# First stage written out, x product behind output product, feature one-hots split between VectorE and GpSimd

**Profiler page.** The page is one execution under the profiler, slowest core; times in us unless marked ns, Lnnn a source line. Parts: engine busy times, 40 slices in busy tenths (PEclk is TensorE's granted clock), DMA queues, the critical chain, the costliest instruction groups (busy, mean ns, idle before and its releaser), DMA issues.

```text
span 2924.0 us, 51935 instructions
## 1 busy us (share of the span) xinstructions
PE 2405.2 (82%) x18584; PEld 1913.3 (65%) x18584; DVE 1973.8 (68%) x3870; ACT 1021.2 (35%) x1659; POOL 1318.1 (45%) x1379
## 2 busy tenths in 40 slices
PE   7786777777779999999999955778777877778787
PEld 6675666666668888888777745555555555555554
DVE  8897999999983433343444446677777777777775
ACT  0004666666660000000111124444544445444444
POOL 1382000000006774771000037777777777777750
PEclk9999999999999999999999977899999999999999
DMA  3016555655559998997666634666666666666654
GB/s 84 8 23 156 224 218 222 233 220 218 226 207 348 343 340 291 330 325 277 238 238 238 239 124 133 184 203 199 201 199 208 203 200 200 198 206 202 203 178 124
DMA packets 231496, 614.98 MB, mean 210 GB/s; under 512 B 62908, under 2 KB 160022, under 8 KB 202304
## 3 DMA queue, kind: packets, MB, share of 16 engines
q1 hardware_dynamic: 158832, 403.92, 40.3%
q0 software_dynamic: 58416, 148.17, 16.7%
q10 hardware_dynamic: 14112, 61.02, 5.9%
HBM read 518.02 MB, written 95.80 MB: 210 GB/s over the span
## 4 chain that ended last, share of the span: by engine, by line
PE 48%; ACT 20%; DVE 13%; issue 8%; DMA 3%; POOL 3%; ACTq 3%; DVEq 1%; POOLq 0%; SPq 0%
PE acc L1715 12%; PE pair L1762 7%; ACT r_l L838 6%; PE acc L1728 5%; DVE sc L1271 4%; PE acc L1661 4%; ACT r_zq L782 4%; PE pair L1779 4%; ACT r_l L840 3%; PE psA L1599 3%; POOL r_rows L706 2%; DVE r_rows L1269 2%; ACTq L765 2%; PE pair L1681 1%; PE pair L1798 1%
## 5 line engine op out<-in xcount | busy, mean ns | idle before, releaser
L706 POOL DMA_INDIRECT r_rows<-kv_tab,idx_cur x882 | 835.1, 947 | 274.0 <-issue 272.5
L1715 PE MATMUL acc<-r_zq,r_rows 128*128 128x256 f16 x3920 | 433.3, 273 | 6.3 <-DMA r_rows<-adj 4.4
L1715 PEld LDWEIGHTS acc<-r_zq,r_rows 128*128 128x128 bf16 x3920 | 384.5, 98 | 52.2 <-issue 4.6
L696 POOL DMA_INDIRECT r_oh<-z_tab,src_all x324 | 316.1, 975 | 135.0 <-issue 101.6
L1762 PE MATMUL pair<-r_zq,r_l 128*128 128x128 f32 x1764 | 239.5, 291 | 157.1 <-DVE r_rows L1269 88.2
L1779 PE MATMUL pair<-r_oh,r_w 128*128 128x512 bf16 (+1 forms) x1716 | 363.6, 367 | 0.0
L782 ACT CAST r_zq<-pair 128x784 bf16<-128x784 f32 x392 | 305.6, 836 | 163.9 <-PE pair L1681 163.4
L1762 PEld LDWEIGHTS pair<-r_zq,r_l 128*128 128x128 f32 x1764 | 216.9, 198 | 190.3 <-DVE r_rows L1269 108.0
L688 POOL DMA_DIRECT2D z_tab<-r_zq x49 | 26.4, 539 | 614.6 <-DVE r_zq L1079 614.6
L1836 PE MATMUL acc<-r_rows,r_oh 128*128 128x136 f32 x1764 | 228.7, 291 | 87.1 <-DVE r_rows L1283 87.1
L1728 PE MATMUL acc<-r_zq,r_rows 128*128 128x256 f16 x2401 | 293.6, 273 | 1.9 <-DVE r_zq L1079 1.9
(11 more groups left out here) (229 smaller groups left out, 3628.7 us busy)
## 6 DMA issues: line engine op xcount, KB each, us to landing
r_rows<-adj SPq DMA_DIRECT2D x129, 1568.0 KB
adj<-r_zq SPq DMA_DIRECT2D x49, 1568.0 KB, 5.4
r_oh<-adj SPq DMA_DIRECT2D x132, 512.0 KB, 4.3
r_rows<-in_edge_attr ACTq DMA_DIRECT2D x49, 1152.0 KB, 5.7
r_tab<-drow_tab SPq DMA_DIRECT2D x49, 576.0 KB, 4.4
r_rows<-kv_tab,idx_cur POOLq DMA_INDIRECT x882, 3.2
r_rows<-adj SPq DMA_DIRECT2D x12, 640.0 KB, 4.4
kv_tab<-store POOLq DMA_DIRECT2D x49, 128.0 KB, 6.1
```

Source lines behind the costliest of these rows:

```text
L696: pool.indirect_dma_start(zrows[:, n % 2, k, :], None, z_tab[t], bass.IndirectOffsetOnAxis(ap=src_all[:, w, k:k + 1], axis=0)).then_inc(s_ ...
L706: pool.indirect_dma_start(rows[:, w.mod(2), k * D2:(k + 1) * D2], None, kv_tab, bass.IndirectOffsetOnAxis(ap=idx_cur[:, w.mod(2), k:k + 1] ...
L1715: m = mm(acc[:, G % 2, 0:D2], aslot[:, d % 3, s, :], z[:, s, :], start=(s == 0), stop=(s == NW - 1))
```

**Old kernel.**

| what | value |
|---|---|
| time, median of 3 runs | 2927.53 us (2925.74 to 2928.43) |
| the profiled execution: its time, its span | 2925.7 us, 2924.0 us |
| busy over the span: TensorE, VectorE, ScalarE, GpSimd | 82%, 68%, 35%, 45% |
| busy between 600 and 800 us (first stage): TensorE, VectorE, ScalarE, GpSimd | 156.89, 183.33, 136.69, 8.07 us |
| DMA share, 600 to 800 us | 0.60 |
| granted TensorE clock, 600 to 800 us | 1.00 |

**Computes.**

```python
summed = segment_sum(edge_attr, dst, n)          # 128 features of each edge
agg = summed / max(count, 1)
h = concatenate([x, agg], axis=1) @ W1 + b1      # 256 -> 256
h = (h - mu) * rsqrt(var + 1e-05) * gamma + beta
h = where(h >= 0, h, prelu_a * h) @ W2 + b2      # 256 -> 128
x = layernorm(x + h)
# layer 2: three steps of degree-normalised propagation, then @ W.T
# layer 3: attention over the edges (scores clipped to -5..5, exp, weighted sum)
# layer 4: h = x_comb + sum over neighbours of x_comb, with
#          x_comb = concatenate([x, segment_sum(edge_attr @ We + be)]); relu(h @ W1 + b1) @ W2 + b2
```

**Patch.** The loop over windows 4 to 47 of the first stage is written out on every engine but the sync engine. GpSimd makes one-hots 8 to 17 of each window, VectorE 0 to 7. On TensorE the x product (three matmuls that give `hneg` and the sum product) moves from behind block 3 to behind the output product, ahead of block 8; it and the attention stage's last product read the feature sum in `ST` without a copy in `sT`. On ScalarE the two square roots stand ahead of the fourth cast (q = 3), not the fifth, and the first edge load comes earlier.

```diff
@@ -43,6 +43,7 @@
...
 CREDIT = 2
+KD = 8
 L1_STEPS = 3
@@ -157,10 +158,8 @@
...
         tables_ready()
-    with eng.Fori(0, (NW - 5) // 2) as i:
-        for h in range(2):
-            body(W(i, h + 4, 2), W(i, h + 3, 2), W(i, h + 2, 2))
-    body(W(0, NW - 1, 0), W(0, NW - 2, 0), W(0, NW - 3, 0))
+    for v in range(4, NW):
+        body(W(0, v, 0), W(0, v - 1, 0), W(0, v - 2, 0))
     body(None, W(0, NW - 1, 0), W(0, NW - 2, 0))
@@ -488,9 +488,9 @@
...
-        TP1, TC1, MM1, VAR1, H1 = 3 * NW, 3 * NW, NW, 2 * NW, NW
-        TP2, TC2, MM2, VAR2, H2 = 5 * NW, 5 * NW, 3 * NW, 3 * NW, 3 * NW
-        TP3, TC3, MM3, VAR3, H3 = 6 * NW, 7 * NW, 4 * NW, 4 * NW, 4 * NW
+        TP1, TC1, MM1, VAR1, H1 = 3 * NW, 2 * NW, NW, 2 * NW, NW
+        TP2, TC2, MM2, VAR2, H2 = 5 * NW, 4 * NW, 3 * NW, 3 * NW, 3 * NW
+        TP3, TC3, MM3, VAR3, H3 = 6 * NW, 5 * NW, 4 * NW, 4 * NW, 4 * NW
@@ -682,11 +683,16 @@
...
             def usual_case():
-                def store_z(w, G):
-                    pool.wait_ge(s_z, w.v + 1)
-                    pool.sem_inc(s_spare, 1)
-                    pool.dma_start(z_tab[0][bass.ds(w.v * P, P), :], zp[0][:, bass.ds(w.v, 1), :].rearrange("p a d -> p (a d)")).then_inc(s_zst[0], 16)
-                windows(pool, 0, store_z)
+                pool.wait_ge(s_dloc, 1)
+                pool.wait_ge(s_rep, 3)
+                for w in range(NW + 3):
+                    if w < NW:
+                        pool.wait_ge(s_edge, w + 1)
+                        for k in range(KD, K):
+                            nc.gpsimd.tensor_scalar(oh[:, w % 2, k, :], iota_f[:, :], dloc[:, w, k:k + 1], None, ALU.is_equal).then_inc(s_ohp, 1)
+                    if w >= 3:
+                        pool.wait_ge(s_z, w - 2)
+                        pool.dma_start(z_tab[0][(w - 3) * P:(w - 2) * P, :], zp[0][:, w - 3, :]).then_inc(s_zst[0], 16)
                 for n, (t, w) in enumerate(GATHERED):
@@ -750,22 +756,24 @@
...
             nc.scalar.activation(clip[:, :, :], clip[:, :, :], ACT.Sqrt).then_inc(s_sqrt, 1)
-            def copy_tables(half):
-                for n, (table, a, b) in enumerate(TABLE_COPIES):
-                    act.wait_ge(s_ct, half * 4 + n + 1)
-                    at = (half * HALF + a) * CB
-                    copy((comb_t, lo_t)[table][:, at:at + (b - a) * CB], (psA if n % 2 == 0 else acc[:, 0, :])[:, 0:(b - a) * CB]).then_inc(s_ctc, 1)
-            copy_tables(0)
-            act.wait_ge(s_fold, 1)
-            copy(l3_m[:, :], psA[:, 0:D]).then_inc(s_foldc, 1)
-            copy(l3_v[:, :], psA[:, D:2 * D]).then_inc(s_foldc, 1)
-
             def load_edges(w):
...
                               ).then_inc(s_ea[w.mod(2)], 16)
+
+            def copy_tables(half):
+                for n, (table, a, b) in enumerate(TABLE_COPIES):
+                    act.wait_ge(s_ct, half * 4 + n + 1)
+                    at = (half * HALF + a) * CB
+                    copy((comb_t, lo_t)[table][:, at:at + (b - a) * CB], (psA if n % 2 == 0 else acc[:, 0, :])[:, 0:(b - a) * CB]).then_inc(s_ctc, 1)
+            act.wait_ge(s_first, 3)
+            load_edges(W(0, 0, 0))
+            copy_tables(0)
+            act.wait_ge(s_fold, 1)
+            copy(l3_m[:, :], psA[:, 0:D]).then_inc(s_foldc, 1)
+            copy(l3_v[:, :], psA[:, D:2 * D]).then_inc(s_foldc, 1)
@@ -795,11 +803,9 @@
...
                         act.wait_ge(s_edge, e.v + 1 + CREDIT)
-                        copy(sT[:, :], acc[:, e.mod(2), 0:P]).then_inc(s_tc, 1)
                         copy(at_window(ST, e), acc[:, e.mod(2), 0:P]).then_inc(s_tc, 1)
...
                         copy(sT[:, :], at_window(ST, e)).then_inc(s_tc, 1)
-                        act.sem_inc(s_tc, 1)
                 if w is not None:
@@ -808,9 +814,9 @@
...
                         load_edges(w.plus(1))
-                    if f is not None and q == 4:
+                    if f is not None and q == 3:
                         std_of(f.v * 2 + 2)
-                    if e is not None and q == 4:
+                    if e is not None and q == 3:
                         hidden_std(e.v * 2 + 1)
@@ -843,8 +849,11 @@
...
                 act.wait_ge(s_tp, TP2 + w.v + 1)
+                if not root:
+                    copy(xT[:, :], psA[:, 0:P]).then_inc(s_tc, 1)
+                    return
+                copy(sT[:, :], at_window(ST, w)).then_inc(s_spare, 1)
                 copy(xT[:, :], psA[:, 0:P]).then_inc(s_tc, 1)
-                copy(sT[:, :], at_window(ST, w)).then_inc(s_tc, 1)
@@ -1052,8 +1060,8 @@
...
                 return V.tensor_tensor(
-                    oh[:, w.mod(2), :, :], at_window(dloc, w).unsqueeze(2).to_broadcast([P, K, P]),
-                    numbers.unsqueeze(1).to_broadcast([P, K, P]), ALU.is_equal)
+                    oh[:, w.mod(2), 0:KD, :], dloc[:, w.v, 0:KD].unsqueeze(2).to_broadcast([P, KD, P]),
+                    numbers.unsqueeze(1).to_broadcast([P, KD, P]), ALU.is_equal)
@@ -1658,14 +1666,22 @@
...
                 for k in range(a, b):
+                    if k == KD:
+                        pe.wait_ge(s_ohp, (w.v + 1) * (K - KD))
                     m = mm(acc[:, w.mod(2), 0:P], ea[:, w.mod(2), k, :], oh[:, w.mod(2), k, :], start=(k == 0), stop=(k == K - 1))
...
-            def l0(w, e, f, tables=None):
+            def l0(w, e, f, tables=None, general=False):
                 for b in range(WB):
+                    if e is not None and b == QB:
+                        pe.wait_ge(s_tc, e.v * 2 + 2)
                     if f is not None and b == QB:
                         l0_out(f)
+                    if e is not None and b == QB:
+                        mm(psA[:, D2:2 * D2], xT[:, :], w1a, start=True, stop=False)
+                        mm(psA[:, D2:2 * D2], ones3[:, :], bias3[:, 0:D2], start=False, stop=True)
+                        mm(psA[:, 0:D2], sT[:, :] if general else ST[:, e.v, :], w1b, start=True, stop=True).then_inc(s_mm, 1)
                     if e is not None and b == 3 * QB:
@@ -1682,11 +1698,6 @@
...
                             m.then_inc(s_blk, 1)
-                    if e is not None and b == 3:
-                        pe.wait_ge(s_tc, e.v * 3 + 3)
-                        mm(psA[:, D2:2 * D2], xT[:, :], w1a, start=True, stop=False)
-                        mm(psA[:, D2:2 * D2], ones3[:, :], bias3[:, 0:D2], start=False, stop=True)
-                        mm(psA[:, 0:D2], sT[:, :], w1b, start=True, stop=True).then_inc(s_mm, 1)
                 if tables is not None:
@@ -1839,17 +1850,17 @@
...
                 if e is not None:
-                    l2_end(e, e)
+                    l2_end(e, e, general=False)
                 if c is not None:
...
-            def l2_end(w, G):
+            def l2_end(w, G, general=True):
                 pe.wait_ge(s_h, H2 + w.v + 1)
                 turn(psA[:, 0:P], xs[:, :], ident[:, :]).then_inc(s_tp, 1)
-                pe.wait_ge(s_tc, TC2 + w.v * 2 + 2)
+                pe.wait_ge(s_tc, TC2 + w.v + 1)
                 mm(psB[:, 0:D], xT[:, :], l3_w1a[:, :], start=True, stop=False)
-                mm(psB[:, 0:D], sT[:, :], l3_m[:, :], start=False, stop=True).then_inc(s_mm, 1)
+                mm(psB[:, 0:D], sT[:, :] if general else ST[:, w.v, :], l3_m[:, :], start=False, stop=True).then_inc(s_mm, 1)
```

More of the change, by code:

```diff
@@ L454, in build @@
         s_zst = [sem(f"z_rows_stored{t}") for t in range(SPARSE_STEPS)]; s_zg = [sem(f"z_rows_gathered{i}") for i in range(2)]
+        s_ohp = sem("l0_late_onehots_ready")
         s_oh16 = sem("sparse_onehot_ready")
@@ L620, in any_case @@
                 sp.wait_ge(g_tab, 1)
+                sp.wait_ge(s_ea[0], 16)
                 rounds(sp, load_round)
@@ L888, in usual_case @@
             def usual_case():
-                load_edges(W(0, 0, 0))
                 skewed_twice(act, l0, lambda: copy_tables(1))
@@ L1868, in usual_case @@
                 l0(W(0, 3, 0), W(0, 2, 0), W(0, 1, 0))
[L1869 to L1872, removed]
+                for v in range(4, NW):
+                    l0(W(0, v, 0), W(0, v - 1, 0), W(0, v - 2, 0))
                 l0(None, W(0, NW - 1, 0), W(0, NW - 2, 0))
@@ L1923, in l0_window @@
                     l0_turn(None, w)
-                    l0(None, w, None)
+                    l0(None, w, None, general=True)
                     l0_out(w)
```

**Outcome.** Run time went up by 1.5%.

The changed kernel takes 2972.55 us (2966.76 to 2973.33, 4 runs) against 2927.98 us before (2925.74 to 2930.16): ratio 1.0148, 95% interval 1.013 to 1.0166. It is slower by 45 us. The profiled executions have spans of 2965.1 and 2924.0 us, 41.1 us apart.

A forecast was written before the change was run, and what follows sets the result against it. The prediction took the first stage's chain through ScalarE and TensorE as the bound: 0.5 us in 47 windows (24 us) plus about 9 us in the attention stage, in all 33 us, giving 2895 us, between 2850 and 2940.

The forecast's parts named there:

- That the chain runs through ScalarE and TensorE and not through VectorE: First stage: waits run through ScalarE and TensorE in a 12.73 us window, though VectorE is busy 11.65 us of it.
- The step that failed first: First stage: waits and addresses written out as constants take 0.6 to 1.0 us off each window's chain.
- The term set against it: First stage: x product behind four more counting products and the output product makes the hidden copy 0.5 us later.
- That the attention stage would gain about 9 us by the copy left out: Attention stage: the sT copy (0.21 us) stands on the chain; without it 49 windows save about 9 us.
- The way to the slower side that was named: First stage: GpSimd one-hots stop VectorE, 2.9 us against 1.4 saved; window about 13.3 us, 2946 us; slower by over 0.2%: 0.23.

**Why the prediction was wrong.**

The main cause: TensorE runs its pieces in order, and the change put the output product (0.68 us, nothing in the chain waits for it) ahead of the x product, for which ScalarE's hidden copy (`hneg`), the edge load and all casts behind it wait. The window grew from 12.73 to 13.25 us, and the later cast left TensorE idle for 2.2 us in one piece in each window (1.3 before), after which, in some windows, part of its work ran at the lower clock. With the x product alone put back behind block 3, the changed kernel took 2904.01 instead of 2972.55 us; with the x product alone moved, the kernel before took 2997.61 instead of 2931.66 us. With the x product left at its new block, but ahead of the output product, the window was 12.43 us and the time 2912.71 us, so it is the order of the two and not the later block that lengthens the chain. The first stage grew by 54.7 us: 38.8 for the move in the chain and 29.5 for the clock, less 13.6 that the rest of the change saved.

Point by point:

- That the chain runs through ScalarE and TensorE and not through VectorE was right. With VectorE's one-hot alone cut from 18 to 8 columns and GpSimd making the rest, the time did not change (ratio 0.9995, 0.9985 to 1.0005).
- **The step that failed first**: that writing the stage out would take 0.6 to 1.0 us from a window's chain, out of 2.6 us labelled "issue" and register read. Before, the chain has 0.05 us of hidden copy and 0.86 us of register read behind it; after, 0.37 us of copy and 0.51 us of read. The label moved, the sum hardly did. From hidden copy to second cast the chain shrank by 0.12 us. With the x product put back, the written-out stage, the dropped sum copy (0.17 us in the chain before) and the rest of the change are together worth 12.70 - 12.43 = 0.27 us (from one second cast to the next), where the forecast was 0.77 to 1.17.
- **The term set against it was too small as well**: the hidden copy was to come about 0.5 us later by the move. It came 0.63 us later than before, but that is net of the dropped sum copy, which the prediction had counted as a gain of its own. Against the changed kernel with the x product put back it came 0.80 us later, and the window was 0.82 us longer. So the net of a window was +0.52 us and not -0.5.
- **The step that was missing**: the clock. It was 1.00 in the stage before and 0.94 after, and the prediction put no price on it. With the counting product of block 11 repeated ten times in the pause, the clock was 1.00 again and the time 30 us lower, at an unchanged window of 13.24 us. The Trainium skill says on its page TensorE: Matmul & The Clock Gate, Part 1, that a monitor sets TensorE's clock to one of two levels by how busy it has lately been; the trace agrees (0.93 in 400 to 800 us with the pause of 2.2 us, 1.00 with ten more products in it and 1.3 us left).
- That the attention stage would gain about 9 us by the copy left out was right: 8.4 us. Its first group of products lasts 1113.7 to 1114.3 us in the three kernels with the copy and 1105.2 to 1105.8 in the five without it. (The 0.21 us that the prediction took, 49 times, would have been 10.3.)
- The way to the slower side that was named, GpSimd holding VectorE up, is not what happened. (By its own figures VectorE's window would have been 11.65 - 1.4 + 2.9 = 13.15 us and not 13.3, and the time about 2938 us and not 2946.) VectorE's comparisons took 972 and 680 ns beside GpSimd's work, 962 and 684 before (the second 716 with the split alone, where the time did not move). GpSimd's instructions were the ones that grew: at the stage's start, while VectorE ran nothing, it made a one-hot every 580 ns (20 in 11.60 us); in the mean of the stage one took 894. The Trainium skill's page SBUF — State Buffer, in "Who interferes with whom", says that a VectorE instruction with two inputs in SBUF contends with a GpSimd instruction that reads SBUF, and that the order of issue decides who blocks. The trace agrees with the first in GpSimd's durations; on VectorE the most that shows is 32 ns (684 to 716).

The split has one cost that the sum also left out. Before, TensorE waited 10.0 us for the stage's first edge load; the change issues it earlier, and TensorE then waited 9.2 us for GpSimd's first one-hots, which stand behind the gathers of the set-up. With all one-hots on VectorE the first row was stored 8.8 us earlier (268.4 against 277.2 us), though the last was not (932.9 against 932.4). GpSimd's timeline in the changed kernel:

```profile
235.46 0.93 POOL L670 DMA_INDIRECT r_st<-edge_tab,row_i  x1 [0.30 <-issue]
236.43 11.60 POOL L692 TENSOR_SCALAR r_oh<-iota_f,r_dst 128x128 f32<-128x128 f32 x20
```

What the split costs the changed kernel is open: without it the ratio was 1.0094 (1.0077 to 1.0112) instead of 1.0148 (1.013 to 1.0166), some 0.5% less, but the two profiled spans are equal (2965.6 and 2965.1 us), so that the traces do not show where it lies. What moving the square roots did by itself was not tried.

**What to carry to other kernels.**

Before work is reordered on an in-order engine, ask which of two pieces the chain waits for; that piece goes first, even if the other is short (0.68 us here). Shares labelled "issue" or register work in a chain are no promise that they vanish: take out of the sum only what no earlier instruction on the same engine would fill. And where TensorE's clock is full, a change that gathers its waits into one longer pause may have to be charged with the clock too; here that was 29.5 of the 54.7 us by which the stage grew.

**What the runs showed of the hardware that was not expected.**

- Work added to TensorE made the kernel faster: ten more counting products in each window's pause, 2972.55 to 2942.78 us. In the runs with the x product behind the output product and the pause left open, the mean clock of 280 to 860 us was 0.92 to 0.95; in the kernel before, with the x product put back, with the split alone and with the pause shortened by the added products it was 1.00.
- With the x product ahead of the output product at block 8 the window is as short as with it behind block 3 (12.43 us), and still the clock is 0.98 and the stage 9.6 us longer (596.5 against 586.9). In 400 to 800 us TensorE's listed waits add up to 70.1 us there, and to 86.3 in the kernel before at clock 1.00; its longest wait for a cast is 1.8 us there and 1.3 before. Over the eight kernels it is this longest wait that goes with the clock (1.3 to 1.6 us at 1.00, 1.8 at 0.98, 2.4 to 2.5 at 0.92 to 0.95); which length costs nothing was not tried.
- A 128x128 f32 comparison on GpSimd took 590 ns at the least, 773 in the median and 1813 at the most, where VectorE took 1306 ns for eight of them.
